# Second layer's queries projected with dimensions on partitions, and expert weights spread by DMA

### What does this kernel compute?

```python
# mixture of experts, E = 8, DE = 176, DS = 352
shared = jax.nn.silu(x @ Ws_gate) * (x @ Ws_up) @ Ws_down
scores = jax.nn.softmax(x @ W_router, axis=-1)
topk_vals, topk_idx = jax.lax.top_k(scores, 2)
combine = jnp.einsum('bsk,bske->bse', topk_vals, jax.nn.one_hot(topk_idx, E))
h = silu(einsum('td,edh->eth', xf, We_gate)) * einsum('td,edh->eth', xf, We_up)
routed = einsum('etd,te->td', einsum('eth,ehd->etd', h, We_down), combine)

# second attention: 16 heads, 64 rotated and 128 plain dimensions of each query
q = (x @ Wq).reshape(B, S, 16, 192)
q = concatenate([q[..., :128], apply_rope(q[..., 128:])], axis=-1)
# apply_rope: (x1 * cos - x2 * sin, x2 * cos + x1 * sin) for even and odd x
attn = softmax(where(mask, einsum('bqhd,bkhd->bhqk', q, k) * scale, lowest))
```

### Which lines change?

Experts: the weights of each sequence's experts are stored to DRAM, and SyncE's DMA queue loads each expert's row into the 128 partitions of a tile, with a ring of eight rows; the spreading matmul is gone. The three tiles of the shared experts come first and are multiplied by nothing.

Second attention: the query weights are stationary and the tokens moving, so that queries come out with dimensions on partitions, two banks for the first and second halves of the rotated dimensions of four heads, four more for the latent dimensions. VectorE makes four products of such a pair of banks with two turned tables of cosines and sines, GpSimd adds them, ScalarE and VectorE split the sums, and 16 DMAs of 32 partitions by 512 numbers lay the heads in place. The latent dimensions are copied out by ScalarE and VectorE, one head at a time. The tables are made in the attention's prologue by 8 transposes, and the weights of the rotated dimensions are split there in 8 pieces instead of 2. The places of the steps are new in the second attention.

```diff
@@ steps of the feed-forward @@
             if moe:
                 add("router")
+                add("weights", 1)
+                add("project", 0)
                 opening("routerT")
+                add("project", 1)
                 opening("logits")
-                add("project", 0)
-                add("weights", 1)
                 opening("share")
-                add("project", 1)
-                add("table")
...
-            if moe:
-                add("spread", t, ring=True)
             beside(t, 3)
             add("product", t)
+            if moe and tiles[0] == 0 and t == 0:
+                opening("rank")
+                opening("combine")
+                opening("even")
@@ feed-forward, VectorE @@
+                        product = hf if routed(t) else hg
+                        nc.vector.tensor_tensor(product[:, t % 2, :], sg[:, t % 2, :], ub[t % 2][:],
                                                 ALU.mult).then_inc(hf_done, 1)
-                        if moe:
-                            c = last_item(steps, s, "spread", t)
-                            dve.wait_ge(misc_ready, item + c + 1)
+                        if routed(t):
+                            j = t % NT - SHARED
+                            dve.wait_ge(row_landed[j // 3], (b + t // NT + 1) * (16 * pieces(j)))
                             dve.wait_ge(hf_done, b * NT + t + 3)
-                            nc.vector.tensor_tensor(hg[:, t % 2, :], hf[:, t % 2, :], misc[c % 2][:],
-                                                    ALU.mult).then_inc(misc_free, 1)
+                            nc.vector.tensor_tensor(hg[:, t % 2, :], hf[:, t % 2, :], rows[:, j % ROWS, :],
+                                                    ALU.mult).then_inc(hg_done, 1)
 @@ feed-forward, TensorE @@
-                    if kind == "spread":
-                        t, = args
-                        whose = n if t % NT < AHEAD else b
-                        if t % NT == 0:
-                            pe.wait_ge(misc_free, item + last_item(steps, s, "combine") + 3)
-                        nc.tensor.matmul(bank[:], spread[:, t % NT * P:(t % NT + 1) * P], weights_of(whose, slice(0, P)),
-                                         start=True, stop=True).then_inc(misc_ready, 1)
@@ feed-forward, SyncE @@
+            def store_weights(n):
+
+                first = 0 if n == 0 else n * NMISC + BEFORE + EXTRA * (n > 1) - NMISC
+                steps = prologue if n == 0 else opening if n == 1 else body
+                sp.wait_ge(misc_free, first + last_item(steps, len(steps), "combine") + 3)
+                sp.dma_start(c_dram[n], weights_of(n, slice(0, NE))).then_inc(cT_stored, 16)
+                sp.wait_ge(cT_stored, 16 * n + 16)
+
+            def spread_row(n, j):
+
+                if j >= ROWS:
+                    sp.wait_ge(hg_done, routed_count(n, j - ROWS + SHARED) + 1)
+                elif n > 0:
+                    newest = j + ROWS if j + ROWS < ROUTED else j
+                    sp.wait_ge(hg_done, routed_count(n - 1, newest + SHARED) + 1)
+                for lo, hi, e in owners(j):
+                    row = c_dram[n, e, :]
+                    sp.dma_start(rows[lo:hi, j % ROWS, :], bass.AP(tensor=row.tensor, offset=row.offset, ap=[[0, hi - lo], [1, SEQ]])
+                                 ).then_inc(row_landed[j // 3], 16)
...
+                if moe and t >= 6:
+                    if t == 6:
+                        store_weights(0)
+                    for j in range(ROUTED):
+                        if j // 3 == t - 6:
+                            spread_row(0, j)
@@ steps of the attention @@
+    def pair(p, g):
+
+        for half in range(2):
+            add("turn", p, g, half, count["pair"], ring="m")
+        number[p, g] = count["pair"]
+        count["pair"] += 1
+
     def query(p):
-        return [lambda c=c: rope("query", p, c) for c in range(TT * (2 if latent else 1))]
+        if latent:
+            return [lambda g=g: pair(p, g) for g in range(2)] + [lambda c=c: add("plain", p, c, ring="m") for c in range(4)]
+        return [lambda c=c: rope("query", p, c) for c in range(TT)]
+
+    def split(p):
+        return [lambda g=g: add("part", p, g, number[p, g]) for g in range(2)] if latent else []
...
-        return [lambda i=i: add("queryT", p, i, ring="m") for i in range(HPAIR if latent else HPAIR // 2)]
+        if latent:
+            return [lambda n=n: add("gather", p, n, number[p, n]) for n in range(2)]
+        return [lambda i=i: add("queryT", p, i, ring="m") for i in range(HPAIR // 2)]
...
+        q, part, gather = query(p), split(p), queryT(p)
+        return [q[0], q[2], part[0], gather[0], q[3], q[1], q[4], part[1], gather[1], q[5]]
@@ attention, GpSimd @@
+                    if kind == "turn" and args[2] == 1:
+                        pool.wait_ge(misc_free, item("m", i) + 5)
+                        nc.gpsimd.tensor_tensor(turned_f[:, 0, :], turned_f[:, 0, :], turned_f[:, 1, :], ALU.subtract)
+                        nc.gpsimd.tensor_tensor(turned_f[:, 2, :], turned_f[:, 2, :], turned_f[:, 3, :],
+                                                ALU.add).then_inc(turned_added, 1)
@@ attention, ScalarE @@
+                    if kind == "part":
+                        act.wait_ge(turned_added, item("pair", args[2]) + 1)
+                        nc.scalar.activation(turned[:, 1, :], turned_f[:, 0, :], ACT.Copy)
+                        nc.scalar.activation(turned[:, 3, :], turned_f[:, 2, :], ACT.Copy).then_inc(turned_high, 1)
+                    if kind == "plain":
+                        p, c = args
+                        for h in range(2):
+                            ins = nc.scalar.activation(qa[64:128, p % 2, 2 * c + h, :], bank[64 * h:64 * h + 64, :], ACT.Copy)
+                        ins.then_inc(high_done, 1)
@@ attention, VectorE @@
+                    if kind == "turn" and args[2] == 1:
+
+                        pairs += 1
+                        first, second = misc[(i - 1) % 4][:], misc[i % 4][:]
+                        dve.wait_ge(misc_ready, item("m", i) + 1)
+                        dve.wait_ge(pair_moved, item("pair", args[3]) * 16 * PAIR)
+                        cos, sin = w["turn_tables"]
+                        nc.vector.tensor_tensor(turned_f[:, 0, :], first, cos[:], ALU.mult)
+                        nc.vector.tensor_tensor(turned_f[:, 3, :], first, sin[:], ALU.mult).then_inc(misc_free, 1)
+                        nc.vector.tensor_tensor(turned_f[:, 1, :], second, sin[:], ALU.mult)
+                        nc.vector.tensor_tensor(turned_f[:, 2, :], second, cos[:], ALU.mult).then_inc(misc_free, 1)
+                    if kind == "part":
+                        dve.wait_ge(turned_high, item("pair", args[2]) + 1)
+                        nc.vector.tensor_tensor(turned[:, 0, :], turned_f[:, 0, :], turned_f[:, 1, :], ALU.subtract)
+                        nc.vector.tensor_tensor(turned[:, 2, :], turned_f[:, 2, :], turned_f[:, 3, :],
+                                                ALU.subtract).then_inc(turned_low, 1)
+                    if kind == "plain":
+                        p, c = args
+                        for h in range(2):
+                            ins = nc.vector.tensor_tensor(qb[64:128, p % 2, 2 * c + h, :], bank[64 * h:64 * h + 64, :],
+                                                          qa[64:128, p % 2, 2 * c + h, :].bitcast(F32), ALU.subtract)
+                        ins.then_inc(misc_free, 1)
@@ attention, TensorE @@
+                    if kind in ("turn", "plain"):
+                        off = args[0] * QW + (args[1] * 256 + args[2] * P if kind == "turn" else 512 + args[1] * P)
+                        wh, wl = (t[:, :, off:off + P] for t in w["query"])
+                        terms = [(ws[:, k, :], xs[:, k, :]) for k in range(KD)
+                                 for ws, xs in ((wh, xTh), (wh, xTl), (wl, xTh))]
+                        for t, (st, mv) in enumerate(terms):
+                            ins = nc.tensor.matmul(bank[:], st, mv, start=(t == 0), stop=(t == len(terms) - 1))
...
-                            pe.wait_ge(misc_free, item("m", last(steps, s, "queryT", p)) + 5)
+                            if latent:
+                                newest = {a[1]: a[2] for k, a, _ in steps[:s] if k == "gather" and a[0] == p}
+                                pe.wait_ge(pair_moved, (item("pair", newest[1]) + 1) * 16 * PAIR)
+                                pe.wait_ge(misc_free, item("m", last(steps, s, "plain", p)) + 5)
+                            else:
@@ attention, SyncE @@
+                    if kind == "gather":
+                        p, g, n = args
+                        sp.wait_ge(turned_low, item("pair", n) + 1)
+                        for half in range(2):
+                            for q, part in ((qa, 1 if half == 0 else 3), (qb, 0 if half == 0 else 2)):
+                                for h in range(HG):
```

(91 more changed lines are left out.)

121 lines of the change are left out of this document (53 added, 68 removed).

### Where does the old version spend its time?

The page is one execution under the profiler, slowest core; times in us unless marked ns, Lnnn a source line. Parts: engine busy times, 40 slices in busy tenths (PEclk is TensorE's granted clock), DMA queues, the critical chain, the costliest instruction groups (busy, mean ns, idle before and its releaser), DMA issues. The chain is left out here.

```text
span 2038.5 us, 28338 instructions
## 1 busy us (share of the span) xinstructions
PE 1851.9 (91%) x8031; PEld 1337.1 (66%) x8031; DVE 1318.4 (65%) x3087; ACT 1112.7 (55%) x2102; POOL 906.6 (44%) x757
## 2 busy tenths in 40 slices
PE   5889889999898999898799999899999999997997
PEld 3666666666666666665577877777667667664776
DVE  5666766767667667764476765567657666644665
ACT  2686667777677667766433232256456465564221
POOL 3476646767577656765100000155446345442000
PEclk8899999999999999998899999799999999998999
DMA  2001101110111001111410012000000000003000
GB/s 99 22 28 38 33 24 51 39 42 29 50 38 44 28 27 53 33 33 33 122 38 1 1 41 87 1 2 18 11 18 23 7 17 21 17 12 88 12 22 21
DMA packets 37755, 67.41 MB, mean 33 GB/s; under 512 B 13808, under 2 KB 16496, under 8 KB 37104
## 3 DMA queue, kind: packets, MB, share of 16 engines
q1 hardware_dynamic: 37616, 65.77, 10.3%
HBM read 62.46 MB, written 2.88 MB: 32 GB/s over the span
## 5 line engine op out<-in xcount | busy, mean ns | idle before, releaser
L1429 POOL TENSOR_TENSOR a_probs_l<-a_probs,a_probs_h 128x512 fp32r<-128x512 f32 x320 | 427.5, 1342 | 279.2 <-ACT a_probs L1500 162.2
L1429 POOL TENSOR_TENSOR lent_high<-a_probs,lent_high 128x512 fp32r<-128x512 f32 x160 | 207.3, 1296 | 255.2 <-ACT a_probs L1500 154.3
L1500 ACT ACTIVATE a_probs<-a_score 128x512 f32<-128x512 f32 x480 | 286.1, 596 | 26.0 <-POOL lent_high L1429 22.6
L1498 ACT ACTIVATE a_probs_h<-a_score 128x512 fp32r<-128x512 f32 x320 | 191.9, 600 | 198.3 <-PE a_score L1877 194.2
L567 ACT ACTIVATE f_sg<-f_gate 128x512 f32<-128x512 f32 x88 | 52.7, 598 | 272.0 <-PE f_gate L755 271.9
L1498 ACT ACTIVATE lent_high<-a_score 128x512 fp32r<-128x512 f32 x160 | 96.0, 600 | 152.0 <-PE a_score L1877 150.8
L1671 DVE CUSTOM_DVE_ANT_0 a_misc<-a_misc,layer_mask_row 128x384 f32<-128x384 f32 (+1 forms) x256 | 154.6, 645 | 28.2 <-PE a_misc L1846 24.4
L1877 PE MATMUL a_score<-a_qa,a_keyh 128*128 128x512 f32 x320 | 138.3, 432 | 32.4 <-ACT a_probs L1500 27.5
L1846 PE MATMUL a_misc<-a_keyh,a_qa 128*128 128x512 f32 (+3 forms) x512 | 158.8, 391 | 8.1 <-DVE a_mcol L1671 8.1
L1509 ACT ACTIVATE a_drow<-a_pv 1x512 f32<-1x512 f32 x192 | 113.2, 589 | 96.6 <-PE a_pv L1890 92.8
L1890 PE MATMUL a_pv<-a_probs_h,a_Vh 128*128 128x512 f32 x320 | 149.0, 466 | 5.0 <-POOL a_probs_l L1429 4.1
(11 more groups left out here) (258 smaller groups left out, 4741.8 us busy)
## 6 DMA issues: line engine op xcount, KB each, us to landing
a_rtile<-a_recips SPq DMA_DIRECT2D x120, 128.0 KB, 2.9
f_stage<-in_f_weights SPq DMA_DIRECT2D x22, 384.0 KB, 3.5
a_wq_raw<-in_a_query SPq DMA_DIRECT2D x16, 512.0 KB, 3.7
t_wo<-in_a_out SPq DMA_DIRECT2D x16, 512.0 KB, 3.6
t_wo<-a_recips SPq DMA_DIRECT2D x56, 128.0 KB, 2.9
a_rowsums<-a_drow SPq DMA_DIRECT2D x192, 2.0 KB
t_out<-a_recips SPq DMA_DIRECT2D x4, 512.0 KB, 6.2
t_out<-in_a_wo SPq DMA_DIRECT2D x1, 2048.0 KB, 8.0
```

The costliest lines, as they stand in the source:

```text
L1429: nc.gpsimd.tensor_tensor(probs_l[:, i % 2, :], probs[:, i % WHOLE, :], probs_h[:, i % 3, :].bitcast(F32), ALU.subtract).then_inc(lows_rea ...
L1498: nc.scalar.activation(probs_h[:, i % 3, :], score[i % 2][:], ACT.Exp, scale=scale)
L1500: nc.scalar.activation(probs[:, i % WHOLE, :], score[i % 2][:], ACT.Exp, scale=scale).then_inc(probs_ready, 1)
```

### How fast was the old version?

| what | before |
|---|---|
| median of 3 runs | 2036.28 us |
| lowest and highest | 2028.75, 2036.43 us |
| the profiled execution | 2040.33 us |
| its span | 2038.5 us |
| TensorE busy (matmuls) | 1851.9 us, 91% |
| VectorE busy | 1318.4 us, 65% |
| ScalarE busy | 1112.7 us, 55% |
| GpSimd busy | 906.6 us, 44% |
| DMA | 67.41 MB, 33 GB/s mean |

### What happened to the run time?

The edit cost 1.6% of the run time.

| what | before | after |
|---|---|---|
| median of 4 runs | 2034.14 us | 2066.57 us |
| ratio to before | 1 | 1.0165, 95% interval 1.0143 to 1.0188 |
| the profiled execution's span | 2038.5 us | 2061.6 us |
| TensorE busy | 1851.9 us, 91% | 1813.1 us, 88% |
| ScalarE busy | 1112.7 us | 1134.3 us |

The change made the kernel slower by 1.65%, where 1.4% faster was forecast. TensorE is busy 39 us less, and the span is 23 us longer. Where it went is seen by cutting the two traces at four landmarks of TensorE: the first transpose of the experts' input, the first fold of weights in the second attention, the first score matmul and the last one.

A forecast was written before the change was run, and what follows sets the result against it. TensorE was taken to bound both changed places. From 2036 us: less 12 (spreading matmuls) and 32 (query transposes), plus 9 (three sequence starts), 7 (prologue) and 2 (ScalarE stalls), less 2 (idle before transposes), gives 2008 us, range 1988 to 2030.

The forecast's parts named there:

- TensorE bounds the kernel in both places: Experts' feed-forward and second attention: TensorE busy 30.00 of 30.00 us and 140 of 150 us, so work leaving it saves about full price.
- The spreading matmuls: Experts' feed-forward: 56 matmuls that spread rows go, at 0.22 us each, saving 12 us; DMA brings the rows instead.
- The transposes: Second attention: 256 transposes of queries go, a union of 37 us with 4 us idle before them, counted as 32 us saved.
- ScalarE and GpSimd are beside the path: Second attention: GpSimd gets lighter and ScalarE heavier, off TensorE's path; ScalarE's stalls behind GpSimd's addition cost 2 us.
- What comes back: Second attention's four sequence starts: first maxima wait for two bursts of 16 DMAs, 3 us at three starts, 7 in the prologue.
- The sum: Whole kernel: savings and costs added to 2036 us give 2010, less 2 us for idle ahead of the transposes, 2008 us.
- The way to end slower: SyncE's queue, second attention: bursts take 8 us, not 3, stalling TensorE 5 us or more per head pair; about 2050 us; slower 0.07.

### Why was the prediction wrong?

The forecast was 2008 us (1988 to 2030), faster than before; the kernel took 2066.57 us, 1.0165 of before. The step that failed is the price of laying the queries in place: a burst of 16 DMAs was put at 3 us, mostly behind slack, and VectorE's wait for it at nothing. The main cause of the loss is that the rotated queries are now laid in place by bursts of 16 small DMAs. SyncE's queue needs 10 us to issue a burst (0.63 us a DMA), and VectorE, having one tile for the products, stands until the last has landed before it can begin the next pair, 48 us in 8 waits; everything behind it in its order stands too. With each burst cut into 4 DMAs of four times the size and nothing else changed, the kernel took 2030.1 us, a ratio to before of 0.9985 instead of 1.0165: 37 us, more than the 33 us that the change lost. With the DMAs left as they were but read from another tile, so that VectorE did not wait, it came down by 22 us; with only 64 of the 256 DMAs left, by 21.

The trace of before held the price already. These are DMAs of its own on the same queue, in the same stage (count, ns min/median/max of an issue, first and last start):

```profile
L1985 SPq DMA_DIRECT2D t_wo<-a_recips x56: 444/543/869, 1403.3 to 1844.6; - x56
```

At some 0.55 us each, 16 in a row make 9 us (an estimate), three times what the forecast took.

Point by point:

- **TensorE bounds the kernel in both places, so what leaves it is worth its price.** True for the experts and true for the second attention before the change (500 us busy of 529 in its four sequences). It was taken for granted that this stays so after it. With the change TensorE was idle 62 us in the four sequences instead of 29, and 32 instead of 8 us in the prologue.
- **The spreading matmuls, 12 us.** Right. The experts' stage fell by 12.6 us, and the experts' half of the change alone measured a ratio of 0.993, 14 us (8 to 20). The DMAs that replace them cost nothing that a trace or that run shows.
- **The transposes, 32 us.** Nearly right as a price of TensorE's queue. From the start of one to the next start is 0.109 us in the median, and 256 of them make 28 us. They were paid back before they could show; with four DMAs a burst and no additions the four sequences took 512.0 us, 16.8 less than before.
- **ScalarE and GpSimd are beside the path.** Wrong: both are idle about half of the time, but busy time does not show their place in the chain. VectorE's products wait in GpSimd for the additions, those in ScalarE for the first split, that in VectorE for the second, and each engine stands in its own order meanwhile: ScalarE 66 us, with the exponentials of the score units behind it. The forecast gave this 2 us. Part of those 66 us is the bursts again: without VectorE's wait for them it was 20.4 us. Leaving out the 32 additions took 15 us off the change, and 20 us off once the bursts were short. That is the price of having the additions on GpSimd; whether it comes from the longer chain or from the 33 us of work that they give GpSimd in the four sequences was not separated.
- **What comes back: 7 us in the prologue, 3 us at each of three seams, a burst of 3 us behind 7 us of slack.** This is the step that failed. The burst is 10 us of issue and 2 us of landing, and none of the rows that the forecast went by had the time of a DMA's issue in it. The prologue lost 15.7 us net of its saved transposes. Worse, only the wait of the first maxima was counted (it measured 21 us, 15 of them in the prologue) and not VectorE's wait for the same landing, which stands in the diff as one line, is passed 16 times and measured 48 us.
- **The sum.** 37 us for the many small DMAs and 20 us for GpSimd's additions are 57 us. The forecast missed by 59 us, or by 62 when both times are taken as ratios to before. The kernel with the small DMAs made large and the additions left out took 2009.5 us, a ratio of 0.9886. That it comes so near to the forecast's 2008 us does not bear out the forecast, which had the additions in it.
- **The way to end slower** was named rightly: 256 small DMAs issued one by one, a burst of 8 us rather than 3 and a time of about 2050 us. Slower was given a chance of 0.07. The size was too small, 8 us for what took 11.6 us until VectorE went on, and the stall was put in TensorE's waits, 5 us for every pair of heads, where TensorE waited 21 us for the bursts in all and VectorE 48 us.

The clock took part, it seems as a follower; no run changed the clock alone, so this is argued and not shown. In the four sequences TensorE was granted half speed, the 1.2 GHz level, for 6.8 us before and for 30.7 us with the change, all but 3.4 us of that within 26 us of a seam between two sequences. In the second eight heads of each of the first three sequences (the last 20 of a sequence's 40 score units) TensorE's pauses of over 0.35 us add up to 11 to 13 us with the change and to 5 us before. Half speed for 24 us more costs at most about 12 us, an estimate. It is not what the large DMAs gave back: with them the low clock is 34.9 us in the four sequences, which are 25 us shorter. With the additions left out as well it is 17.1 us. What it would take to keep it from falling was not tried.

### What carries over to other kernels?

Cost a DMA by its issue as well as by its landing: multiply the number of DMA instructions in a burst by the queue's time for one (0.63 us here, for 64 KB as for 256 KB), which a trace of the kernel before often holds already, and cut the data so that there are few. Where an engine overwrites what a DMA reads, find that wait in the diff and ask what else stands behind it in the engine's order; with one tile the DMA's whole time can turn into that engine's, here 48 us in 8 waits. A second tile was not tried. And when work leaves the engine that bounds, look at the new chain of hand-overs from engine to engine, link by link, before taking the saving at face value.

### What did the runs show that was not expected?

VectorE's operation on two operands in SBUF was held up when GpSimd's had just started. The second split of a pair, line 1696, took 0.68 us in the median and up to 1.77. Three of 16 took 1.76 us or more, and each had GpSimd's subtraction started 0.08 to 0.09 us ahead of it; in the other 13 GpSimd started later or not at all, and they took 0.68 us. Here is the first slow one in the timeline of the change, with GpSimd's subtraction of a score unit, line 1498, started just ahead of it:

```profile
1487.61 0.68 DVE L1695 TENSOR_TENSOR a_turned<-a_turned 128x512 fp32r<-128x512 f32 x1
...
1488.12 1.31 POOL L1498 TENSOR_TENSOR lent_high<-a_probs,lent_high 128x512 fp32r<-128x512 f32 x1 [0.98 <-ACT a_probs L1575]
1488.21 1.76 DVE L1696 TENSOR_TENSOR a_turned<-a_turned 128x512 fp32r<-128x512 f32 x1
```

VectorE's 1.76 us are GpSimd's time to its end at 1489.43 (1.2 us) and then most of a usual 0.68 us. The Trainium skill, "SBUF — State Buffer" (SBUF: two separate sides), says that a VectorE operation with two SBUF inputs and a GpSimd operation that reads SBUF share one pair of ports, and that whichever starts first keeps it for its whole instruction. The trace agrees. It is small here: line 1696 averages 0.89 us over 16, which is 3 us in all. The products of the same pair read one operand from PSUM and take 0.68 to 0.69 us on average, also where they began 0.4 us into one of these GpSimd subtractions.

The experts' half alone also had a shorter prologue of the second attention in its profile, 47.6 against 55.5 us, though nothing there was changed: its granted clock was 0.89 in that stretch against 0.76 before. One profile each is too little to say why. Measured against this kernel, the change's prologue of 71.2 us is 23.6 us longer and not 15.7, so the stage's loss is known only to within some 8 us.
